# A decoder layer on one core: q's first zeros written by ScalarE, row maxima through other PSUM banks, w1 loaded third, all instruction orders rewritten

## The chip, the core and the metric

The kernel runs on one core of a Trainium2 chip. The core has five engines that run side by side and wait for each other by semaphores: TensorE (PE, matrix products), VectorE (DVE), ScalarE (ACT), GpSimd (POOL) and SyncE (SP, which here only issues DMA transfers). The metric is device microseconds (us) of one execution, fast when low.

## The reference

The layer works on `x` of 4 batches x 256 tokens x 256 channels, in float32:

```python
x = x + attn(layernorm(x), Wqkv, Wo)      # 16 heads of 16, rotary embedding, causal mask, softmax
x = x + xattn(layernorm(x), ctx, mask)    # scores against ctx, softmax over unmasked rows, weighted ctx
x = x + ffn(layernorm(x), gate, w1, w2, w3, sw1, sw2, sw3)
# ffn: 8 experts of 176 hidden units, the top 2 of each token weighted by softmax, and one shared expert of 352
#      hidden = silu(x @ w1) * (x @ w2);  y = hidden @ w3
```

The hidden units of all experts and of the shared one are laid side by side: 14 tiles of 128.

## The kernel before

The work is cut into named steps. A step is a short piece of one engine's program, `name.number`, and a table `ORDER` gives for each engine the order in which it runs its steps; nothing else sets the order. Every step begins with the semaphore waits that it needs, so an engine stands still at a step whose input is late, with all that is listed behind it.

The steps of a batch's attention, for batch b (0 to 3) and its two token tiles n = 2b and 2b + 1:

- `ln1.b` DVE takes mean and variance of x, POOL turns them into scale and shift, `ln1n.b` ACT normalises (two ACTIVATEs into `xn`), `xt.b` PE transposes and ACT copies to `xt_s`.
- `qk.n` PE multiplies by the q and k weights, DVE multiplies by the rotary tables (`rope_c`, `rope_s`), POOL adds (`rot`). `sh.n` ACT writes high parts of q and k into `stk` (two copies), POOL the low parts. `tr.4n` to `tr.4n+3` PE transposes `stk` into a PSUM bank, ACT copies out: two quarters of q to `q_t` (two copies each), two of k to `k_t` (one each).
- `v.b`, `vm.b` the values: PE product, then ACT and DVE by turns split them into three bf16 parts.
- `m.12b` to `m.12b+11` the row maxima: for each of 12 fills PE writes scores and the causal mask into a bank, DVE reduces it to `negm`. Fills 0 to 3 of a batch use its first token tile only, fills 4 to 11 need both. `mt.b` PE transposes the maxima, ACT copies them to `negm_t`, SP sends them by DMA into row 112 of `q_t`, where the score products pick them up.
- `s.12b` to `s.12b+11` scores, with ACT's exp; three of them make a group of four heads, `h.4b` to `h.4b+3`: ACT copies `prob` to float16 `prob_hi` (128x1536), POOL subtracts to get `prob_lo`. `pv` PE multiplies by the values, DVE adds up. Then `on`, `ot`, `wo` finish the attention; `ln2`, `t2`, `xs`, `pt`, `xc`, `ro` are the cross attention, `ln3`, `t3`, `lg`, `rk`, `ct` the norm and gate of the ffn.

`q_t` holds heads in pairs; the half of a pair's rows that belongs to the other head must be zero. `q_t` has two buffers, batch b uses b % 2. `zero.0` and `zero.1` are two DVE memsets (L592) over 64 rows each, both buffers at once.

The ffn: `w12.0` to `w12.6` split w1 in a high part (ACT copies) and a low part (POOL subtracts), `w12.7` to `w12.13` split w2 in the same way, `w3.0` to `w3.13` split w3. `up.0` to `up.27` (two groups of tokens x 14 tiles) PE multiplies by w1 and w2, ACT takes silu, DVE multiplies and, for expert tiles, multiplies by the gate weights `comb_b`, which SP broadcasts from DRAM in 18 transfers (`cb.0`, `cb.1`) after `ct` has written them there. `dn` multiplies by w3. `y.0`, `y.1` DVE adds, SP stores. `early.k` and `late.k` on PE are k products of zeros that fill gaps.

PSUM has eight banks. `ps_st` (3 and 4) takes the transposes of `tr` and, before, all row maxima; `ps_s` (5 and 6) takes the scores of `s`; `ps_x1` (0) the transposes of `xt` and the products of `v`.

SP issues loads in one queue, in the order of the code: x of batch 0, wqkv, cos, sin, x of batch 1, wo, gate, mask, x of batches 2 and 3, four context halves, w1, w2.

Of the kernel before, what the change touches and what calls it, by code (L numbers as in the profile page):

```python
# [5 lines left out]
ALU = mybir.AluOpType  # L6
ACT = mybir.ActivationFunctionType
AX = mybir.AxisListType
F32 = mybir.dt.float32
# [42 lines left out]
        ln1.0 mt.0 mt.1 ro.0 mt.2 w3.0 ct.0 mt.3 ro.1 ct.1 cb.0 ct.2 y.0 ct.3 cb.1 y.1  # L52
    """,
    "POOL": """
        ln1.0 ln1.1 tr.7 ln1.2 ln1.3 qk.0 w12.0 sh.0 qk.1 w12.1 sh.1 w12.2 qk.2 w12.3 w12.4 sh.2 qk.3 w12.5 sh.3
        w12.6 qk.4 qk.5 h.0 sh.4 h.1 h.2 sh.5 h.3 h.4 ln2.0 h.5 h.6 h.7 qk.6 sh.6 ln3.0 qk.7 sh.7 h.8 h.9 ln2.1 h.10
        w12.7 w12.8 w12.9 w12.10 h.11 w12.11 h.12 ln3.1 h.13 w12.12 w12.13 h.14 h.15 w3.0 w3.1 ln2.2 w3.2 w3.3 w3.4
# [3 lines left out]
        ln1n.0 xt.0 ln1n.1 w12.0 v.0 w12.1 w12.2 vm.0 w12.3 sh.0 ln1n.2 xt.1 w12.4 tr.0 sh.1 tr.1 tr.2 w12.5 w12.6  # L61
        tr.3 tr.4 sh.2 tr.5 tr.6 v.1 tr.7 vm.1 sh.3 mt.0 xt.2 tr.8 tr.9 ln1n.3 tr.10 tr.11 s.0 s.1 tr.12 tr.13 s.2
        tr.14 tr.15 s.3 s.4 h.0 s.5 sh.4 sh.5 h.1 s.6 s.7 s.8 h.2 s.9 s.10 mt.1 s.11 h.3 tr.16 tr.17 tr.18 tr.19
        tr.20 s.12 s.13 tr.21 tr.22 s.14 tr.23 ot.0 h.4 s.15 s.16 s.17 h.5 s.18 s.19 v.2 ln2n.0 s.20 t2.0 vm.2 s.21
        h.6 s.22 s.23 xt.3 h.7 xs.0 pt.0 sh.6 mt.2 tr.24 ln3n.0 tr.25 sh.7 tr.26 t3.0 s.24 tr.27 tr.28 s.25 lg.0
# [10 lines left out]
        zero.0 ln1.0 ln1.1 zero.1 ln1.2 ln1.3 qk.0 v.0 vm.0 qk.1 qk.2 qk.3 v.1 m.0 m.1 m.2 m.3 m.4 m.5 m.6 m.7 m.8
        m.9 m.10 m.11 vm.1 qk.4 qk.5 m.12 m.13 m.14 m.15 m.16 m.17 m.18 m.19 pv.0 m.20 m.21 m.22 m.23 pv.1 pv.2 pv.3
        on.0 m.24 wo.0 ln2.0 m.25 m.26 pv.4 m.27 m.28 m.29 v.2 m.30 vm.2 xs.0 m.31 m.32 m.33 pv.5 qk.6 m.34 m.35
        xc.0 pv.6 ro.0 ln3.0 qk.7 pv.7 on.1 t3.0 lg.0 rk.0 m.36 m.37 m.38 wo.1 ln2.1 m.39 m.40 v.3 m.41 m.42 m.43
        m.44 m.45 m.46 m.47 pv.8 vm.3 xs.1 pv.9 pv.10 xc.1 ro.1 ln3.1 pv.11 on.2 t3.1 pv.12 lg.1 rk.1 pv.13 up.0  # L80
# [938 lines left out]
```

## Time and profile before

| | |
|---|---|
| runs | 293.19 and 295.03 us, median 294.11 |
| profiled execution | 292.65 us, of which 291.2 us from the first instruction to the last (the span) |
| busy share of the span | PE 94%, PE weight loads 73%, ACT 60%, DVE 56%, POOL 41% |
| mean granted clock of TensorE | 0.988 of full speed |
| chain that ended last, by engine | PE 51%, POOL 13%, ACT 11%, DVE 8%, SP queue 6%, issue 5%, DMA 5% |

Busy shares are means over stages with different limits. The chain is followed back from the last instruction, at each step to what released it, so it passes through the engine that set the pace in each stretch. A busy PE is not PE at its peak, as its matmuls overlap.

### The profile page before, as it was taken

The page shows a single profiled execution, that of the slowest core. Times are in us where ns is not written, and L with a number is a line of the kernel's source. Part 1 is how long each engine was busy: PE and PEld are TensorE (multiplying, and loading weights), DVE is VectorE, ACT ScalarE, POOL GpSimd, SP SyncE. Part 2 cuts the span into 40 slices and gives each one's busy share as a digit, 9 for nine tenths or more (in the row PEclk, how much of TensorE's full clock was granted, in tenths as well). Part 3 has the DMA queues.
Part 4 walks back from the last instruction along what each step waited for, and adds up shares of the span by engine and source line. Part 5 has one row for each costly group of instructions (what it writes and reads, how often), then busy time and mean ns, then how long its engine had stood idle before and what let it go on. Part 6 is the DMA issues. An engine that isn't in the chain of part 4 may idle for free.

```text
span 291.2 us, 4956 instructions
## 1 busy us (share of the span) xinstructions
...
## 2 busy tenths in 40 slices
...
DMA packets 11880, 17.10 MB, mean 59 GB/s; under 512 B 1904, under 2 KB 8272, under 8 KB 11856
## 3 DMA queue, kind: packets, MB, share of 16 engines
...
## 4 chain that ended last, share of the span: by engine, by line
PE 51%; POOL 13%; ACT 11%; DVE 8%; SPq 6%; issue 5%; DMA 5%; POOLq 0%; DVEq 0%; ACTq 0%
PE bank L747 18%; PE bank L854 10%; POOL prob_lo L394 7%; PE bank L760 7%; SPq L270 6%; DMA comb_b<-comb_dram 4%; PE bank L905 3%; PE bank L800 2%; PE bank L754 2%; DVE negm L578 2%; POOL w_lo L400 2%; PE bank L824 2%; PE bank L779 2%; PE bank L786 1%; ACT k_t L491 1%
## 5 line engine op out<-in xcount | busy, mean ns | idle before, releaser
L394 POOL TENSOR_TENSOR prob_lo<-prob,prob_hi 128x1536 f16<-128x1536 f32 x16 | 49.8, 3120 | 18.6 <-ACT prob_hi L510 18.6
L747 PE MATMUL bank<-x_hi,w_hi 128*128 128x512 f32 x112 | 45.2, 404 | 0.5 <-DVE h_c L715 0.4
L747 PE MATMUL bank<-x_hi,w_lo 128*128 128x512 f32 x112 | 44.0, 393 | 0.0
L747 PE MATMUL bank<-x_lo,w_hi 128*128 128x512 f32 x112 | 43.8, 391 | 0.0
L545 ACT CAST h_hi<-h_c 128x512 fp32r<-128x512 f32 x28 | 17.3, 619 | 40.1 <-PE bank L854 25.3
L578 DVE TENSOR_REDUCE negm<-bank 128x2 f32<-128x512 f32 (+1 forms) x48 | 32.0, 688 | 9.5 <-PE bank L781 7.2
L854 PE MATMUL bank<-w_hi,h_hi 128*128 128x256 f32 x112 | 32.9, 293 | 0.1
L715 DVE TENSOR_TENSOR h_c<-bank,h_s 128x512 f32<-128x512 f32 x28 | 19.3, 689 | 24.0 <-PE bank L747 16.4
L854 PE MATMUL bank<-w_lo,h_hi 128*128 128x256 f32 x112 | 31.6, 283 | 0.0
L854 PE MATMUL bank<-w_hi,h_lo 128*128 128x256 f32 x112 | 31.6, 283 | 0.0
L729 DVE TENSOR_TENSOR h_lo<-h_c,h_hi 128x512 fp32r<-128x512 f32 x28 | 19.3, 690 | 21.7 <-ACT h_hi L545 21.5
L503 ACT ACTIVATE prob<-bank 128x512 f32<-128x512 f32 x48 | 27.3, 600 | 3.0 <-PE bank L804 2.2
L539 ACT ACTIVATE h_s<-bank 128x512 f32<-128x512 f32 x28 | 16.6, 596 | 18.9 <-PE bank L747 18.8
L760 PE MATMUL bank<-wqkv_s,xt_s 128*128 128x512 f32 (+1 forms) x64 | 24.8, 527 | 0.7 <-ACT xt_s L419 0.7
L747 PEld LDWEIGHTS bank<-x_hi,w_hi 128*128 128x128 f32 x112 | 21.1, 188 | 5.1 <-DVE h_c L715 0.8
L747 PEld LDWEIGHTS bank<-x_hi,w_lo 128*128 128x128 f32 x112 | 21.0, 188 | 4.9
L352 POOL TENSOR_SCALAR vare<-mv 128x2 f32<-128x2 f32 x12 | 3.3, 276 | 51.1 <-DVE mv L564 50.6
L747 PEld LDWEIGHTS bank<-x_lo,w_hi 128*128 128x128 f32 x112 | 21.0, 188 | 3.9
L510 ACT CAST prob_hi<-prob 128x1536 f16<-128x1536 f32 x16 | 23.6, 1476 | 0.4 <-PE bank L824 0.2
L800 PE MATMUL bank<-q_t,k_t 113*128 113x512 f32 (+1 forms) x64 | 23.1, 423 | 0.2
L864 PE MATMUL bank<-still 128*128 128x512 bf16 x73 | 21.0, 401 | 1.4 <-POOL still L339 1.4
L854 PEld LDWEIGHTS bank<-w_hi,h_hi 128*128 128x128 f32 x112 | 21.4, 191 | 1.0 <-DVE h_lo L729 0.5
...
## 6 DMA issues: line engine op xcount, KB each, us to landing
w_raw<-w SPq DMA_DIRECT2D x3, 1792.0 KB, 9.4
comb_b<-comb_dram SPq DMA_DIRECT2D x8, 256.0 KB, 4.6
res<-x SPq DMA_DIRECT2D x4, 256.0 KB, 5.6
ctxt_s<-ctx_t SPq DMA_DIRECT2D x4, 256.0 KB, 4.2
ctx_s<-ctx SPq DMA_DIRECT2D x4, 256.0 KB, 4.2
...
```

What stands on the lines that cost most here:

```text
L270: sp.dma_start(comb_b[p0:p0 + n, j, :], comb_dram[e:e + 1, g * GT:(g + 1) * GT].broadcast_to([n, GT]))\
L394: eng.tensor_tensor(prob_lo[:, b % 2], prob[:, b % 2], prob_hi[:, b % 2], ALU.subtract)\
L503: act.activation(prob[:, g % 2, i, :], ps_s[b % 2][:], ACT.Exp, scale=DH ** -0.5)\
L510: act.copy(prob_hi[:, b % 2], prob[:, b % 2]).then_inc(s["p_hi"], 1)
L578: dve.tensor_reduce(maxes, ps_st[n % 2][:].rearrange("p (r k) -> p r k", r=maxes.shape[-1]), AX.X, ALU.max, negate=True).then_inc(s["sm_ma ...
L715: ins = dve.tensor_tensor(h_c[:, m % 2], h2_bank[m % 2][:], h_s[:, m % 2], ALU.mult)
L729: dve.tensor_tensor(h_lo[:, m % 2], h_c[:, m % 2], h_hi[:, m % 2].bitcast(F32), ALU.subtract)\
L747: ins = pe.matmul(dst, a(k), c(k), start=(k == 0 and i == 0), stop=(k == kt - 1 and i == 2))
L760: ins = pe.matmul(dst, lhs(k), rhs(k), start=(k == 0), stop=(k == KC - 1))
L800: pe.matmul(ps_s[n % 2][:, c * w:(c + 1) * w], k_t[0:SHIFT + 1, b % 2, j, k0:k0 + P], q_t[0:SHIFT + 1, b % 2, j, :, k0:S], start=(c == 0), ...
L854: ins = pe.matmul(y_tile(t), a[:, m % 2, tok], c[:, j, :], start=(n == 0 and i == 0 and t % 2 == 0), stop=(n == FT - 1 and i == 2), skip_g ...
L864: pe.matmul(bk[:], still[:, 0:P], still[:], start=True, stop=True)
```

## The change

- SP: w1 is loaded right behind x of batch 1. Behind it follow gate, mask, x of batch 2, wo, x of batch 3, the contexts and w2.
- The zeros of `q_t`'s first buffer are written by ACT, ahead of all its steps, as two copies of a zero tile over 64 rows x 2048 elements. DVE's `zero.0` and `zero.1` now cover the second buffer only, half the size, and have a semaphore of their own, which the first fill of batch 1 waits for.
- Fills 0 to 3 of batch 0 go into `ps_s` instead of `ps_st`; the first of them waits for the four `tr` copies of the first token tile, the fifth for all eight.
- All five orders are rewritten.

```diff
+            sp.dma_start(w1_raw[:], w1.rearrange("(k p) n -> p k n", p=P)).then_inc(s["w1_in"], 16)
             for part, b in steps("SP"):
...
                 elif part == "ln1" and b == 0:
+                    sp.dma_start(gate_raw[:], gate.rearrange("(k p) n -> p k n", p=P)).then_inc(s["gate_in"], 16)
+                    sp.dma_start(mask_u8[:], mask[None, :, :].broadcast_to([P, B, S])).then_inc(s["mask_in"], 16)
                     load_x(2)
+                    sp.dma_start(wo_s[:], wo.rearrange("(k p) n -> p k n", p=P)).then_inc(s["wo_in"], 16)
                     load_x(3)
...
+            act.wait_ge(s["still_ok"], 1)
+            for i in range(2):
+                rows = slice(SLOT * i, SLOT * (i + 1))
+                act.copy(q_t[rows, 0, :, 1 - i, :], still[rows, None, 0:S].broadcast_to([SLOT, PAIRS, S]))\
+                    .then_inc(s["zero_ok"], 1)
...
-                    dve.memset(q_t[SLOT * b:SLOT * (b + 1), :, :, 1 - b, :].bitcast(F32), 0.0)\
-                        .then_inc(s["zero_ok"], 1)
+                    dve.memset(q_t[SLOT * b:SLOT * (b + 1), 1, :, 1 - b, :].bitcast(F32), 0.0)\
+                        .then_inc(s["zero1_ok"], 1)
...
+                bk = (ps_s if n < PAIRS // 2 else ps_st)[n % 2]
...
+                    if b == 0:
+
+                        pe.wait_ge(s["st_ok"], 4)
+                        pe.wait_ge(s["const"], 2)
+                        pe.wait_ge(s["zero_ok"], 2)
+                    elif b == PAIRS // 2:
+                        pe.wait_ge(s["st_ok"], 4 * NT)
```

Of the order, SP's line changes to `ln1.0 mt.0 mt.1 mt.2 ro.0 w3.0 ct.0 mt.3 ro.1 ct.1 cb.0 ct.2 ct.3 cb.1 y.0 y.1`: before, `y.0` stood ahead of `ct.3` and `cb.1`, and `ro.0` ahead of `mt.2`. Three places of the other engines follow, as rows of each program. Line numbers above L430 are larger by 6 to 14 in the changed kernel.

ACT at its start, up to the first step that follows `vm.0` (`xn` is ln1n, `xt_s` xt, `w_hi` w12, `v_st` v and vm). Before:

```order
L431 ACT_TABLE_LOAD
L431 ACTIVATE xn<-res,shift,rstd 128x256 [waits ln_rstd0]
L431 ACTIVATE xn<-res,shift,rstd 128x256
L419 COPY xt_s<-bank 128x512 [waits xnt_ps0]
L431 ACTIVATE xn<-res,shift,rstd 128x256 [waits xnt_ps0,ln_rstd0]
L431 ACTIVATE xn<-res,shift,rstd 128x256
L447 CAST w_hi<-w_raw 128x512 [waits w1_in]
L463 CAST v_st<-bank 128x32x16 [waits v_ps]
L447 CAST w_hi<-w_raw 128x512 x2
L467 CAST v_st<-bank 128x32x16 [waits v_mid]
L447 CAST w_hi<-w_raw 128x512
```

The same engine now:

```order
L438 ACT_TABLE_LOAD
L438 CAST q_t<-still 64x8x256 [waits still_ok]
L438 CAST q_t<-still 64x8x256
L431 ACTIVATE xn<-res,shift,rstd 128x256 [waits ln_rstd0]
L431 ACTIVATE xn<-res,shift,rstd 128x256
L419 COPY xt_s<-bank 128x512 [waits xnt_ps0]
L453 CAST w_hi<-w_raw 128x512 [waits w1_in]
L431 ACTIVATE xn<-res,shift,rstd 128x256 [waits xnt_ps0,ln_rstd0]
L431 ACTIVATE xn<-res,shift,rstd 128x256
L453 CAST w_hi<-w_raw 128x512
L469 CAST v_st<-bank 128x32x16 [waits v_ps]
L453 CAST w_hi<-w_raw 128x512 x2
```

Two zero copies stand ahead of the first normalisation, and the wait for w1 has moved ahead of the second one.

PE from `tr.7` to the fifth fill, `m.4` (rows `bank<-ident,stk` are tr, `bank<-k_t,q_t` with 128x128 are fills 0 to 3, with 128x256 fills 4 to 11). Before:

```order
L905 MATMUL bank<-ident,stk 128x128 [waits st_ok]
L905 MATMUL bank<-ident,stk 128x128 x3
L779 MATMUL bank<-k_t,q_t 128x128 [waits zero_ok,const,st_ok]
L779 MATMUL bank<-k_t,q_t 128x128 x3
L781 MATMUL bank<-causal_b,ident_b 128x512
L779 MATMUL bank<-k_t,q_t 128x128 x4
L781 MATMUL bank<-causal_b,ident_b 128x512
...
L786 MATMUL bank<-k_t,q_t 128x256 [waits sm_max]
```

The same engine now:

```order
L913 MATMUL bank<-ident,stk 128x128 [waits st_ok]
L913 MATMUL bank<-ident,stk 128x128 x3
L787 MATMUL bank<-k_t,q_t 128x128 [waits sm_max]
L787 MATMUL bank<-k_t,q_t 128x128 x3
L789 MATMUL bank<-causal_b,ident_b 128x512
L787 MATMUL bank<-k_t,q_t 128x128 [waits sm_max]
L787 MATMUL bank<-k_t,q_t 128x128 x3
L789 MATMUL bank<-causal_b,ident_b 128x512
L767 MATMUL bank<-wqkv_s,xt_s 128x256 [waits w_in,xn_hi_ok0]
L767 MATMUL bank<-wqkv_s,xt_s 128x256 x3
L794 MATMUL bank<-k_t,q_t 128x256 [waits sm_max,st_ok]
```

Only fills 2 and 3 stand here now (fills 0 and 1 have moved ahead of `tr.4`, behind `qk.2`), and the product `v.1` stands between them and the fifth fill; before it was ahead of `tr.3`.

ACT from the end of the second batch's exps to `sh.6` (`prob_hi` is h.7, `negm_t` mt.2, `xt_s` xt.3, `tail,xs_sum` xs.0, `tail_t` pt.0, `stk` sh.6). Before:

```order
L503 ACTIVATE prob<-bank 128x512 [waits p_lo,s_ps] x2
L419 COPY xt_s<-bank 128x512 [waits xnt_ps0]
L510 CAST prob_hi<-prob 128x1536 [waits o_ps,p_exp]
L519 ACTIVATE tail,xs_sum<-tail,xs_neg 128x256 [waits xs_ok]
L519 ACTIVATE tail,xs_sum<-tail,xs_neg 128x256
L523 COPY tail_t<-bank 128x512 [waits xpt_ps]
L477 CAST stk<-rot 128x32x16 [waits st_ps,rot_ok]
```

The same engine now:

```order
L509 ACTIVATE prob<-bank 128x512 [waits p_lo,s_ps] x2
L516 CAST prob_hi<-prob 128x1536 [waits o_ps,p_exp]
L502 CAST negm_t<-bank 16x256 [waits shift_ok,mt_ps]
L419 COPY xt_s<-bank 128x512 [waits xnt_ps0]
L525 ACTIVATE tail,xs_sum<-tail,xs_neg 128x256 [waits xs_ok]
L525 ACTIVATE tail,xs_sum<-tail,xs_neg 128x256
L529 COPY tail_t<-bank 128x512 [waits xpt_ps]
L483 CAST stk<-rot 128x32x16 [waits st_ps,rot_ok]
```

The copy of the maxima, `mt.2`, has come ahead of `sh.6` (before it stood behind it), and `xt.3` now stands behind h.7 and mt.2. Behind `sh.6` the scores `s.24` and `s.25` have come ahead of `tr.24`, and `w12.7` has come ahead of `h.8`: on ACT from behind `h.9`, on POOL from behind `h.10`.

## Rows read from the trace of the kernel before

**Rows 1.** Busy time by stage: stretch, its length, busy us, granted clock, DMA share, GB/s.

```profile
0.00:46.00 46.00, 35.81 (x154) 20.60 (x154) 27.92 (x50) 22.60 (x41) 28.38 (x52) 0.93 0.42 152
46.00:115.00 69.00, 66.98 (x562) 49.87 (x561) 39.14 (x89) 59.99 (x104) 38.12 (x28) 1.00 0.04 11
115.00:148.20 33.20, 31.98 (x307) 23.27 (x306) 21.29 (x51) 30.87 (x51) 31.20 (x22) 1.00 0.22 71
148.20:286.90 138.70, 137.12 (x826) 119.34 (x827) 73.31 (x157) 62.43 (x109) 22.36 (x32) 1.00 0.19 47
```

**Rows 2.** Pieces of the chain that ended last: start us, us, what.

```profile
3.28 0.90 issue
4.18 3.47 DVE q_t L592
...
116.33 6.20 POOL prob_lo L394 x2
```

**Rows 3.** Timeline of SP, DVE and ACT, start: start us, us, what, idle before it.

```profile
0.79 1.28 ACT L431 ACT_TABLE_LOAD   x1 [0.79 <-PEq L1013]
0.79 0.45 SPq L253 DMA_DIRECT2D res<-x  x1
...
7.58 0.68 DVE L561 BATCH_NORM_STATS2 stats<-res 128x6 f32<-128x256 f32 x2
...
10.28 1.09 ACT L431 ACTIVATE xn<-res,shift,rstd 128x256 f32<-128x256 f32 x2 [8.21 <-POOL shift L355]
...
18.53 0.62 ACT L447 CAST w_hi<-w_raw 128x512 fp32r<-128x512 f32 x1 [4.31 <-DMA w_raw<-w]
...
24.96 0.58 ACT L488 CAST q_t<-bank 64x512 fp32r<-64x512 f32 x1
...
35.04 0.60 ACT L491 CAST k_t<-bank 128x512 fp32r<-128x512 f32 x1
```

**Rows 4.** Transfers of the first 10 us: size of each, us from issue to landing.

```profile
res<-x SPq DMA_DIRECT2D x1, 256.0 KB, 2.8
...
w_raw<-w SPq DMA_DIRECT2D x1, 1792.0 KB, 9.4
```

**Rows 5.** Busy time by stretch of the loads; the last three columns matter.

```profile
0.00:5.50 5.50, 4.13 (x13) 1.62 (x14) 2.61 (x5) 1.28 (x1) 1.55 (x11) 1.00 0.62 183
5.50:8.60 3.10, 0.82 (x4) 0.19 (x2) 3.01 (x5) 0.00 (x0) 0.00 (x0) 1.00 0.97 309
8.60:14.30 5.70, 2.10 (x6) 1.22 (x7) 4.70 (x6) 2.67 (x5) 4.89 (x14) 0.70 1.03 363
14.30:18.50 4.20, 4.20 (x10) 2.39 (x9) 2.99 (x11) 0.00 (x0) 2.72 (x8) 0.59 1.03 430
```

**Rows 6.** Timeline of POOL: the mask step, start.

```profile
13.22 1.05 POOL L390 TENSOR_SCALAR mask_add<-mask_u 128x1024 bf16<-128x1024 uint8 x1
```

**Rows 7.** Timeline of PE: a product of `qk`, the fifth fill, `mt.0`.

```profile
24.88 1.88 PE L760 MATMUL bank<-wqkv_s,xt_s 128*128 128x512 f32 x4
...
39.05 0.50 PE L786 MATMUL bank<-k_t,q_t 112*128 112x256 f32 x2 [0.15 <-DVE negm L578]
...
45.34 0.39 PE L918 MATMUL bank<-ident,negm 128*16 128x128 f32 x2
```

**Rows 8.** Timeline, end of the attention: `ln3.1` on POOL, `up.0` on PE.

```profile
139.70 0.22 POOL L352 TENSOR_SCALAR vare<-mv 128x2 f32<-128x2 f32 x1
...
148.23 0.47 PE L747 MATMUL bank<-x_hi,w_hi 128*128 128x512 f32 x1 [0.17 <-issue]
```

**Rows 9.** Timeline of ACT and DVE: `h.7`, the last maxima of batch 2, `sh.6`.

```profile
93.72 1.47 ACT L510 CAST prob_hi<-prob 128x1536 f16<-128x1536 f32 x1 [0.16 <-PE bank L824]
...
97.10 1.28 DVE L578 TENSOR_REDUCE negm<-bank 128x2 f32<-128x512 f32 x2
...
99.64 0.62 ACT L477 CAST stk<-rot 128x512 fp32r<-128x512 f32 x1 [2.05 <-POOL rot L374]
```

**Rows 10.** Timeline of PE: `up.17`, after the second group's gate weights.

```profile
248.83 0.50 PE L747 MATMUL bank<-x_hi,w_hi 128*128 128x512 f32 x1 [0.36 <-DVE h_c L715]
```

More of the change, by code:

```diff
@@ L51 @@
     "SP": """
[L52 removed]
+        ln1.0 mt.0 mt.1 mt.2 ro.0 w3.0 ct.0 mt.3 ro.1 ct.1 cb.0 ct.2 ct.3 cb.1 y.0 y.1
     """,
     "POOL": """
[L55 to L57 removed]
+        ln1.0 ln1.1 tr.7 qk.0 ln1.2 sh.0 ln1.3 w12.0 qk.1 w12.1 sh.1 w12.2 qk.2 w12.3 w12.4 qk.3 w12.5 w12.6 sh.2
+        sh.3 qk.4 h.0 h.1 qk.5 sh.4 h.2 h.3 sh.5 h.4 ln2.0 h.5 h.6 h.7 qk.6 sh.6 ln3.0 qk.7 sh.7 w12.7 h.8 h.9 ln2.1
+        h.10 w12.8 w12.9 w12.10 w12.11 h.11 w12.12 h.12 ln3.1 h.13 w12.13 h.14 h.15 w3.0 w3.1 ln2.2 w3.2 w3.3 w3.4
         w3.5 w3.6 w3.7 w3.8 w3.9 w3.10 w3.11 w3.12 w3.13 ln3.2 ln2.3 ln3.3
@@ L60 @@
     "ACT": """
[L61 to L65, printed above, removed]
@@ L71 @@
-        xs.3 pt.3 up.11 dn.11 up.12 ln3n.3 dn.12 up.13 t3.3 dn.13 lg.3 up.14 ct.3 up.15 dn.14 dn.15 up.16 dn.16
-        up.17 up.18 dn.17 up.19 dn.18 up.20 dn.19 up.21 dn.20 dn.21 up.22 dn.22 up.23 up.24 up.25 dn.23 dn.24 up.26
-        dn.25 up.27 dn.26 dn.27
+        ln1n.0 xt.0 w12.0 ln1n.1 w12.1 v.0 w12.2 w12.3 vm.0 sh.0 w12.4 w12.5 w12.6 tr.0 tr.1 tr.2 xt.1 tr.3 sh.1
+        ln1n.2 tr.4 tr.5 sh.2 tr.6 tr.7 sh.3 v.1 mt.0 vm.1 tr.8 tr.9 tr.10 xt.2 tr.11 tr.12 s.0 tr.13 tr.14 s.1
+        tr.15 s.2 s.3 h.0 s.4 s.5 h.1 ln1n.3 s.6 s.7 sh.4 s.8 s.9 h.2 s.10 s.11 h.3 mt.1 sh.5 tr.16 tr.17 tr.18 s.12
@@ L75 @@
     "DVE": """
[L76 to L80, printed above, removed]
```

78 lines of the change are left out of this document (42 added, 36 removed).

## The prediction, made before the changed kernel ran

> **What bounds the kernel now.** I read the busy time by stage first, then the chain of waits, then the timeline of each engine at the places that the chain names. The stages [rows 1] show different limits. Up to 46 us no engine is full: ACT works 22.6 of 46 us. From 46 to 115 us ACT works 60.0 of 69 us and sets most of the pace. From 115 to 148 us POOL works 31.2 of 33.2 us, and the chain goes over to it at 116.3 us [rows 1, 2]. From `up.0` at 148.2 us PE works 137.1 of 138.7 us, so the ffn ends when PE has done its list. A gain at the start therefore reaches the end only if the later stages start earlier by as much and keep their length.
>
> The start is a row of waits. The chain passes DVE's first memset [rows 2]: the mean of x is only taken behind it, at 7.58 us, though x was issued at 0.79 us and took 2.8 us [rows 3, 4], so it lay there at 3.6 us. Later ACT stands 4.31 us for w1, which lands at 18.53 us, with the whole list behind it [rows 3].
>
> **The change, part by part.**
>
> *Zeros.* DVE's small memsets end at 3.3 us [rows 2] and x is there at 3.6 us, so `ln1.0` starts at about 3.7 us, 3.9 us earlier. The first normalisation follows 2.7 us behind, as before (7.58 to 10.28 [rows 3]), at 6.4 us. ACT's two zero copies: a copy of 512 elements takes 0.62 us [rows 3], one of 1536 takes 1.47 us [rows 9], which is 0.83 ns an element, so 2048 take 1.9 us and two 3.8 us. From the end of the table load at 2.1 us [rows 3] they end at 5.9 us, 0.5 us ahead of the normalisation, and cost nothing. They are bounded below by 0.62 us each and above by DVE's 3.47 us for twice the size [rows 2]; at 3.47 us the normalisation comes 2.6 us later, and the wait for w1 below still covers most of that. DVE's two half memsets, 1.74 us each, now stand ahead of `ln1.1`: even with the 0.9 us of idle ahead of each [rows 2] they end by 10.0 us, `ln1.1` by 10.9 us and POOL's part of it at 12.4 us.
>
> *w1 third.* The loads share the engines, so I go by bytes. x, wqkv, cos, sin and x of batch 1 are 1.34 MB; the first mean of batch 1 could be taken at 8.6 us, when 0.183 x 5.5 + 0.309 x 3.1 = 1.97 MB had moved. By the end of w1, 5.15 MB in order, 5.84 MB had moved [rows 5]. So a load is complete when some 0.65 MB more than its place in the order has moved. w1 now ends at 3.17 MB in order, so at 3.83 MB moved, 2.82 MB behind the 1.01 MB of 5.5 us. At 430 GB/s, the rate while the long rows of w1 and w2 moved, that is 6.6 us and 12.1 us; at 309, the rate of the short rows of x, 9.1 us and 14.6 us [rows 5]. I take 12.4 us, near the first, since most of these bytes are w1's own.
>
> *Behind w1.* Gate and mask land right behind it, at about 12.8 us, and POOL's mask step (1.05 us [rows 6]) stands ahead of the first rotation, which ends near 15.4 us; ACT's `sh.0` comes to it at 17.0 us, so it is hidden by 1.6 us. What is queued behind ACT's wait for w1 is `ln1n.1`, `v.0` and all that follows. From there ACT has eleven 512-element copies up to `tr.0` (seven w12, v, vm, two of sh) at some 0.57 us each (0.58 to 0.62 alone, less in a row) and the second normalisation, 1.1 us [rows 3]: 7.4 us. `tr.0` starts at 19.8 us instead of 24.96.
>
> *To the maxima.* From `tr.0` to the end of `tr.7` ACT needed 10.7 us (24.96 to 35.64 [rows 3]). Now PE has `qk.2` (1.88 us [rows 7]) and fills 0 and 1 (1.2 us) ahead of `tr.4`, and ACT has `xt.1` and `ln1n.2` there in place of two w12 and `v.1`: I count 11.9 us, so 31.7 us. Fills 2 and 3 (1.2 us) and `v.1` (1.9 us, as qk) stand on PE behind `tr.7`'s transposes, done at 30.6 us, so the fifth fill starts at 33.7 us. From it to `mt.0` it took 45.34 - 39.05 = 6.3 us [rows 7], DVE's eight reductions. So `mt.0` at 40.0 us: **5.3 us earlier**. The early fills alone would have brought 3.4 us (35.64 to 39.05 [rows 3, 7]); `v.1` gives 1.9 us of that back.
>
> *Middle.* Between `mt.0` and `h.8` ACT's list is the old one plus `vm.1`, which was done before `mt.0`, and `w12.7`, which was done after `h.8`: 2 x 0.6 us. I keep the rest of the order's effect at zero: **1.2 us lost**, `h.8` 4.1 us earlier.
>
> *End of the attention.* POOL loses `w12.7` from its full stretch. I give nothing for it: `up.0` hangs on `ln3.1` (POOL at 139.70, PE 8.5 us later [rows 8]), and ahead of `ln3.1` POOL still has five h and five w12, as before. What follows `ln3.1` on POOL ends earlier, but PE reads it well after.
>
> *ffn.* PE's list is the same. `y.0`'s stores no longer stand ahead of `ct.3` and `cb.1` on SP, so the second gate weights land about 1 us earlier, and the wait of 0.36 us on PE behind them goes [rows 10]: **0.4 us gained**. DVE's `y.0` is later, and no transfer that PE waits for is behind it.
>
> **Sum.** 5.3 - 1.2 + 0.4 = 4.5 us. The profiled execution took 292.65 us, 1.45 us more than its span, and would take 288.1 us. It is the fastest of three (293.19 and 295.03 are the others, mean 293.6); I take the sum from the mean: **289.1 us**, 1.5% less. Telling a change from none takes about 2% here, 5.9 us.
>
> **Rivals.**
>
> *A, faster: the new order also closes gaps in the middle.* ACT stands 9.0 of 69 us between 46 and 115 us [rows 1]. If a third of it goes, 3.0 us, the sum is 7.5 us and the time 286.1 us. For it: ACT has the exps of `h.0` and `h.1` back to back now, with `sh.4` and `sh.5` behind them, so POOL gets its first subtractions sooner. Against it: `sh.5` and `mt.1` now stand between `h.3` and `tr.16`, so the second batch's transposes wait for 1.4 us more of ACT.
>
> *B, slower: `sh.6` waits behind `mt.2`.* ACT's and PE's `mt.2` now stand ahead of `xt.3`, and `qk.6`, its rotation and `sh.6` all follow from `xt.3`. Before, the last maxima of batch 2 ended at 98.4 us, 4.7 us behind the start of `h.7` [rows 9]. If they still end so late, `mt.2` copies at 98.8 us of the old time, `xt.3` ends at 99.7 us, and `qk.6` (1.9 us), the rotary products on DVE behind the cross attention's coefficients (1.8 us) and POOL's sum (1.3 us) put `sh.6` at 104.7 us instead of 99.64 [rows 9], 5.1 us later; `v.2`'s subtraction, 0.7 us, now ahead of the last three maxima, makes it 5.8 us. That is 293.6 - 4.5 + 5.8 = 294.9 us. It decides once the last maximum ends more than about 3 us behind the start of `h.7`. Against it: DVE takes the maxima of batch 2 almost in one row now, so I expect the last of them before `h.7`.
>
> *C: w1 lands late.* At 363 GB/s, the rate of 8.6 to 14.3 us, it lands at 13.3 us, the sum is 3.6 us and the time 290.0 us; at 309 GB/s it lands at 14.6 us, and the time is 291.3 us [rows 5]. For it: x of batch 2 and the mask move in short rows beside w1. Against it: 430 GB/s were held for 4.2 us [rows 5]. The Trainium skill, DMA: Bandwidth & Descriptors, section Specifications, gives about 358 GB/s as the limit of HBM for one core, which would be this rival, with w1 at 13.4 us; the trace, with its 430 GB/s, does not agree with it.
>
> *D: nothing is gained at the start.* If w1's long rows hold the mask back until 19 us, the first rotation, the low parts and `tr.0` come 5.9 us behind it, no earlier than 24.96 us, and only the 0.4 us of the ffn is left: 293.2 us. w1 alone took 9.4 us from its issue [rows 4] behind a longer queue, so I give it little.
>
> **Chances.** Forecast 0.40, A 0.36, C 0.15, B 0.06, D 0.03. The range goes from 285.2 us (A with a sum of 8.4 us) to 291.3 us (C at its worst); what lies outside is the rest of A, B and D. Faster by over 2%: A, 0.36. Within 2%: the forecast, C, D and most of B, 0.62. Slower by over 2%: 0.02, from B with still later maxima.
>
> **What would show it.** The first normalisation near 6.4 us; ACT's first w12 near 12.4 us, with a DMA as its releaser; `tr.0` near 19.8 us; `mt.0` near 40 us; `h.8` on ACT 4.1 us earlier than before; `up.0` near 144 us; PE busy for 137 us from there. I am wrong at the start if w1 lands past 13.5 us, or if the first rotation comes after ACT is ready for it; in the middle if `sh.6` waits for POOL by more than the 2.05 us of before [rows 9], or if `h.8` has moved by another amount than `mt.0` less 1.2 us; in the ffn if PE stands for more than the 1.6 us of before [rows 1].

## The result, and the profile after

The changed kernel took **287.09 us** (median of 11 runs, 285.63 to 289.68); the kernel before, beside it on the same chip, 294.97 us (median of 10, 292.48 to 299.51). The ratio is 0.977, with a 95% interval of 0.973 to 0.982: faster; whether by more or by less than the 2% that the chances of the prediction go by is not settled. The forecast was 289.1 us, its range 285.2 to 291.3. The profiled execution of the changed kernel took 285.63 us, its span is 284.2 us; before, 292.65 and 291.2 us: 7.0 us less.

In some executions, whatever the kernel, the granted clock falls to half for some microseconds and the stages there are longer: the ratios are of the fast executions alone, and such stages behind `mt.0` are marked with a star below and not compared.

To see where the 7.0 us arose, cut both traces at the same four events: `mt.0` on PE, `h.8` on ACT, `up.0` on PE, the last add on DVE. Columns as in [rows 1]. Before:

```profile
0.00:45.34 45.34, 35.16 (x150) 20.31 (x151) 27.38 (x50) 22.36 (x40) 28.38 (x52) 0.92 0.43 155
45.34:114.79 69.45, 67.43 (x563) 49.96 (x563) 39.69 (x90) 60.02 (x103) 38.12 (x28) 1.00 0.04 10
114.79:148.23 33.44, 32.19 (x309) 23.50 (x307) 21.32 (x51) 31.11 (x52) 31.23 (x22) 1.00 0.22 71
148.23:286.89 138.66, 137.11 (x826) 119.30 (x827) 73.27 (x156) 62.40 (x109) 22.33 (x32) 1.00 0.19 47
```

The changed kernel:

```profile
0.00:38.50 38.50, 32.82 (x151) 19.22 (x152) 23.05 (x49) 25.80 (x41) 28.25 (x52) 1.00 0.52 182
38.50:108.22 69.72, 66.03 (x559) 49.41 (x559) 39.40 (x90) 60.65 (x105) 39.38 (x29) 1.00 0.04 10
108.22:142.15 33.93, 31.69 (x305) 23.28 (x303) 22.43 (x55) 30.80 (x52) 30.07 (x21) 1.00 0.21 71
142.15:279.90 137.75, 136.59 (x826) 119.28 (x827) 73.35 (x155) 62.61 (x109) 21.82 (x32) 1.00 0.17 47
```

Start −6.84 us (forecast −5.3), middle +0.27 (+1.2), end of the attention +0.49 (0), ffn −0.91 (−0.4). The start is the whole gain, and its granted clock is 1.00 where it was 0.92. The rows of the start that answer to [rows 3, 6, 7], from the timelines of the changed kernel:

```profile
3.71 0.75 DVE L567 BATCH_NORM_STATS2 stats<-res 128x6 f32<-128x256 f32 x2 [0.44 <-DMA res<-x]
6.49 1.09 ACT L431 ACTIVATE xn<-res,shift,rstd 128x256 f32<-128x256 f32 x2 [0.59 <-POOL shift L355]
11.36 0.62 ACT L453 CAST w_hi<-w_raw 128x512 fp32r<-128x512 f32 x1 [2.39 <-DMA w_raw<-w]
13.00 1.05 POOL L390 TENSOR_SCALAR mask_add<-mask_u 128x1024 bf16<-128x1024 uint8 x1 [0.65 <-DMA mask_u<-mask]
14.13 1.27 POOL L374 TENSOR_TENSOR rot<-rope_c,rope_s 128x512 f32<-128x512 f32 x1
18.52 1.09 PE L913 MATMUL bank<-ident,stk 128*128 128x128 f32 x8 [1.58 <-POOL stk L384]
19.22 0.58 ACT L494 CAST q_t<-bank 64x512 fp32r<-64x512 f32 x1 [0.71 <-PE bank L913]
30.62 1.89 PE L767 MATMUL bank<-wqkv_s,xt_s 128*128 128x256 f32 x8
32.16 0.59 PE L794 MATMUL bank<-k_t,q_t 112*128 112x256 f32 x2
32.91 5.53 DVE L585 TENSOR_REDUCE negm<-bank 128x2 f32<-128x512 f32 x8 [1.40 <-PE bank L796]
38.50 0.39 PE L932 MATMUL bank<-ident,negm 128*16 128x128 f32 x2
```

From top to bottom: the first mean waits only for x; the first normalisation is 3.8 us earlier than in [rows 3]; ACT still waits for w1, now until 11.36 us; POOL waits for the mask, and the first rotation stands behind that step; `tr.0` on PE waits for POOL's low parts, not for ACT. Between the fourth fill and the fifth, `v.1` (30.62) runs on PE, and DVE stands 1.40 us for the fifth (32.91).

### The profile page after: what moved, and what is told of

The parts are those of the page before. It is cut to its first block, busy times and chain, and to the rows that moved or that the text cites. A ratio compares the mean times of both kernels' runs of the same rounds, so it can differ in the third digit from the quotient of the medians.

```text
span 284.2 us, 4943 instructions
## 1 busy us (share of the span) xinstructions
PE 267.8 (94%) x1841; PEld 211.7 (74%) x1841; DVE 159.7 (56%) x349; ACT 179.9 (63%) x304; POOL 119.5 (42%) x133
## 4 chain that ended last, share of the span: by engine, by line
PE 68%; POOL 9%; ACT 6%; DVE 5%; DMA 4%; issue 3%; SPq 3%; DVEq 0%; ACTq 0%; POOLq 0%
PE bank L754 25%; PE bank L767 11%; PE bank L862 11%; PE bank L913 4%; POOL prob_lo L394 3%; SPq L270 3%; PE bank L808 3%; PE bank L787 2%; PE bank L794 2%; PE bank L832 2%; PE bank L761 2%; DMA comb_b<-comb_dram 2%; POOL w_lo L400 2%; ACT q_t L494 2%; PE bank L812 2%
## 5 line engine op out<-in xcount | busy, mean ns | idle before, releaser
L754 PE MATMUL bank<-x_hi,w_hi 128*128 128x512 f32 x112 | 45.5, 406 | 1.3 <-DVE h_c L722 0.8
L767 PE MATMUL bank<-wqkv_s,xt_s 128*128 128x512 f32 (+1 forms) x64 | 22.7, 492 | 1.2 <-ACT xt_s L419 1.1
L352 POOL TENSOR_SCALAR vare<-mv 128x2 f32<-128x2 f32 x12 | 2.6, 219 | 48.4 <-DVE mv L570 47.9
L913 PE MATMUL bank<-ident,stk 128*128 128x128 f32 x128 | 18.6, 279 | 4.5 <-POOL stk L384 2.9
L913 PEld LDWEIGHTS bank<-ident,stk 128*128 128x128 f32 x128 | 14.1, 141 | 11.0 <-POOL stk L384 3.9
```

The lines of the kernel that those rows point to most:

```text
L754: ins = pe.matmul(dst, a(k), c(k), start=(k == 0 and i == 0), stop=(k == kt - 1 and i == 2))
L767: ins = pe.matmul(dst, lhs(k), rhs(k), start=(k == 0), stop=(k == KC - 1))
L913: ins = pe.transpose(ps_st[c % 2][:, j * P:(j + 1) * P], stk[:, n % 2, h:h + 2, :].bitcast(F32).rearrange("p h r -> p (h r)"), ident[:])
```

## The experiments

My theory after the result: all of the gain is made in the start, by three waits that lie beside or behind each other (zeros, w1, fills), and the new order behind `mt.0` is worth nothing. The rivals: the gain comes from the order behind `mt.0`; or one of the three does nothing.

All kernels are the changed one with the edit named. Events in us from the span's start; then the stages from `mt.0` to `h.8`, to `up.0`, to the last add; the median of the runs; the ratio to the kernel before on the same chip with its 95% interval.

| kernel | `mt.0` | middle | end of att. | ffn | runs | ratio |
|---|---|---|---|---|---|---|
| before | 45.34 | 69.45 | 33.44 | 138.66 | | 1 |
| changed | 38.50 | 69.72 | 33.93 | 137.75 | 287.09 | 0.977 (0.973 to 0.982) |
| w1_late | 45.37 | 69.75 | 33.91 | 138.45 | 292.54 | 0.996 (0.993 to 0.999) |
| zeros_dve | 42.77 | 70.17 | 33.91 | 138.27 | 292.56 | 0.996 (0.992 to 0.999) |
| zeros_warm | 40.76 | 71.38* | 36.89* | 137.65 | 288.22 | 0.982 (0.972 to 0.992) |
| fills_late | 40.28 | 70.25* | 34.39* | 137.97 | 288.50 | 0.982 (0.975 to 0.990) |
| mid_old | 38.48 | 71.45 | 33.78 | 137.94 | 289.23 | 0.985 (0.977 to 0.994) |
| rot_first | 37.58 | 69.74 | 33.93 | 137.94 | 284.51 | 0.970 (0.958 to 0.982) |
| v1_late | 38.98 | 72.08* | 36.79* | 137.84 | 287.72 | 0.979 (0.969 to 0.990) |
| rot_v1 | 37.17 | 69.72 | 33.90 | 137.58 | 285.49 | 0.973 (0.961 to 0.985) |
| start_a | 36.28 | 71.04* | 36.86* | 137.58 | 286.62 | 0.970 (0.958 to 0.981) |
| start_b | 35.84 | 70.28 | 34.22* | 138.20* | 284.82 | 0.968 (0.960 to 0.975) |
| start_d | 36.23 | 70.81* | 34.56* | 137.31 | 284.50 | 0.971 (0.966 to 0.975) |
| ffn_old | 39.28 | 69.77 | 34.15* | 141.64* | 290.47 | 0.986 (0.978 to 0.995) |

The medians come from several chips; compare kernels by their ratios. By these only w1_late and zeros_dve are clear of the changed kernel; the rest of the argument rests on events of one profile each. How far such an event moves by itself: mid_old and ffn_old have the changed kernel's start, and their `mt.0` is at 38.48 and 39.28 us, with ACT's first copy of w1 at 11.20 and 12.07 us.

### w1_late: only w1's place undone

```diff
-            sp.dma_start(w1_raw[:], ...)      # behind load_x(1)
                     load_ctx(1)
+                    sp.dma_start(w1_raw[:], ...)
```

> The changed kernel with one thing undone: w1 is loaded behind the context again, ahead of w2; all orders stay. Theory S (the gain is made in the start, and w1 is its largest piece): w1 lands near 18.5 us, as it did in the kernel before, ACT's first w12 starts there instead of at 11.36 us, the first normalisation stays at 6.5 us; from w12.0 to the first copy of tr.0 ACT needs 7.4 to 7.9 us, so tr.0 on ACT at 26.2 us instead of 19.22, mt.0 at 45.5 us instead of 38.50, the time 7 us above the changed kernel's, near 294. Rival M (the gain comes from the new order behind mt.0): mt.0 late by 7 us, but the stages behind it shorter than in the kernel before, the time 3 us or more below the kernel before. Rival H (ACT's later list hides w1): mt.0 less than 3 us later, time within 3 us of the changed kernel's.

ACT and PE in its timeline, and a window (the granted clock stands third from the end):

```profile
18.11 0.62 ACT L453 CAST w_hi<-w_raw 128x512 fp32r<-128x512 f32 x1 [9.07 <-DMA w_raw<-w]
24.33 1.97 PE L913 MATMUL bank<-ident,stk 128*128 128x128 f32 x8 [7.31 <-POOL stk L384]
...
20.00:40.00 20.00, 15.45 (x80) 12.41 (x83) 8.88 (x20) 16.71 (x32) 15.38 (x18) 0.76 0.03 14
```

As theory S had it: w1 at 18.11 us, `mt.0` at 45.37 (45.5 expected). With w1 late, the zeros and the early fills together bring **nothing** at `mt.0` (45.34 before): ACT stands 9.07 us instead of 4.31 [rows 3], with the second normalisation, `v.0` and `sh.0` behind it. The zeros bring nothing as early as `tr.0` (PE at 24.33 us, before 24.01). Behind it the clock hides what the early fills bring: PE stood 7.31 us, the granted clock was 0.50 from 20 to 29 us, and the eight transposes took 1.97 us instead of 1.09. From `tr.0` to `mt.0` it took 21.04 us, in the changed kernel 19.98, in the one before 21.33. So 1.06 of the 6.87 us that w1's late place costs came behind `tr.0`, with the clock, and that `mt.0` met the 45.5 us was partly luck.

### zeros_dve and zeros_warm: only the zeros undone, and then PE's clock kept up

```diff
-        ln1.0 zero.0 zero.1 ln1.1 ...                 # DVE
+        zero.0 ln1.0 ln1.1 zero.1 ...                 # both buffers at once; ACT's two copies are gone
# zeros_warm, besides:
-            idle_products(ps_tail, 16)
+            idle_products(ps_tail, 32)
```

> The changed kernel with one thing undone: DVE writes all zeros of q again, a memset of both buffers ahead of the first mean of x and another behind the second mean; ACT writes none. Theory S: first normalisation at 10.3 us instead of 6.49, the first transposes 3.8 us later; w1 lands at 11.4 us as before the edit and is no longer what ACT waits for; the first rotation hangs on qk.0 (9.03 to 12.8 us), DVE's rotary products and POOL: rot.0 ends near 18 us instead of 15.4, tr.0 on ACT near 21.8 us (2.6 later), mt.0 near 41 us, time 2.5 us above the changed kernel's. Rival H (w1's landing at 11.4 us covers the zeros, so that they never mattered once w1 set the start): tr.0 and mt.0 less than 0.8 us later.

> The kernel with DVE's zeros (zeros_dve) and one thing more: PE runs 32 instead of 16 products of zeros at its beginning, so that it works until about 11.1 us instead of 7.35 and does not stand 4.18 us for the first normalisation. Theory P (of the 4.3 us that DVE's zeros cost at mt.0, a good part is PE's clock, which the rows show at 0.60 and 0.68 of full from 9 to 19 us, after PE has stood): xt.0 takes 0.63 us instead of 1.09, the sixteen products of qk.0, v.0 and qk.1 take 5.6 us instead of 7.08, DVE's first rotary product comes at 15.0 instead of 16.92 us, tr.0 on ACT at 21.6 instead of 23.48 and mt.0 at 40.9 instead of 42.77 us. Rival Z (the later mean of x alone costs the 4.3 us, another wait takes the place of the clock): mt.0 within 0.5 us of 42.77.

PE in zeros_dve, and its windows (the granted clock stands third from the end):

```profile
11.53 1.09 PE L755 MATMUL bank<-ident,xn 128*128 128x128 f32 x4 [4.18 <-ACT xn L431]
13.29 7.08 PE L761 MATMUL bank<-wqkv_s,xt_s 128*128 128x512 f32 x16 [0.68 <-ACT xt_s L419]
...
9.00:12.00 3.00, 0.47 (x3) 0.51 (x4) 2.06 (x4) 1.09 (x2) 2.67 (x8) 0.60 0.67 236
12.00:19.00 7.00, 6.32 (x17) 3.43 (x16) 3.89 (x7) 3.03 (x6) 2.60 (x7) 0.68 1.05 375
```

PE in zeros_warm:

```profile
11.52 0.63 PE L755 MATMUL bank<-ident,xn 128*128 128x128 f32 x4 [1.31 <-ACT xn L431]
12.82 5.55 PE L761 MATMUL bank<-wqkv_s,xt_s 128*128 128x512 f32 x16 [0.68 <-ACT xt_s L419]
```

For zeros_dve I expected `mt.0` 2.5 us later; it came 4.27 us later. What I had left out is the clock: PE stood 4.18 us, the granted clock fell, and the transposes and the sixteen products took 0.46 + 1.53 = 1.99 us more than at the full clock. zeros_warm puts the late mean and the full clock together, and `mt.0` comes 2.01 us earlier (42.77 to 40.76; 40.9 expected). So of the 4.27 us that the zeros are worth, **2.0 are PE's clock**. Sixteen more products of zeros bring the ratio from 0.996 to 0.982; the two intervals touch at 0.992.

The two undone parts do not add up: 6.87 us for w1, 4.27 for the zeros, 6.84 for everything together. They are waits on two paths that meet at `sh.0`: ACT comes to it behind w1, and it needs the first rotation, which starts at 18.36 us in zeros_dve and at 13.64 us in w1_late. The longer path decides, and only both changes together open the way.

### fills_late: only the early fills undone

```diff
-        ... qk.2 m.0 m.1 tr.4 tr.5 qk.3 tr.6 tr.7 m.2 m.3 v.1 m.4 ...      # PE
+        ... qk.2 tr.4 tr.5 qk.3 tr.6 tr.7 v.1 m.0 m.1 m.2 m.3 m.4 ...
# and the first fill waits for all eight tr copies; DVE does m.0 and m.1 behind qk.3
```

> The changed kernel with one thing undone: the first four fills wait for all eight transposes' copies again and stand on PE behind tr.7 and v.1 (banks as in the changed kernel). Theory S (they are what shortens the way from tr.7 to mt.0): tr.4 comes up to 1.1 us earlier, since two fills no longer stand ahead of it, tr.7's last copy on ACT near 30.0 us instead of 31.07; then twelve fills in a row, paced by DVE's reductions: v.1 to 31.3 us, four reductions of 0.66 us behind it, eight of 0.69: mt.0 near 40.2 us, 1.7 us later, time 1.7 us higher. The prediction's own figure for the pair (early fills 3.4 us, v.1 gives back 1.9) would make it 1.5 us. Rival (the early fills cost PE ahead of tr.4 as much as they save behind tr.7): mt.0 within 0.5 us of 38.50.

`mt.0` at 40.28 us, 1.78 us later (1.7 expected): the pair of early fills and `v.1` behind them is worth that.

### mid_old: the old order behind mt.0

```diff
-        <steps of the change behind mt.0 (PE, ACT), vm.1 (DVE), sh.3 (POOL), and its SP list>
+        <those of the kernel before>
```

> The changed kernel with the old order of every engine behind mt.0 (PE, ACT), vm.1 (DVE) and sh.3 (POOL), and the old order of SP; everything up to mt.0 as in the changed kernel. Theory S (the new order behind mt.0 is worth little; the changed kernel's stages behind mt.0 are +0.27, +0.49 and -0.91 us against the kernel before, -0.15 in sum): mt.0 at 38.5 us, mt.0 to h.8 69.5 us, h.8 to up.0 33.4 us, up.0 to the end 138.7 us, time within 1 us of the changed kernel's, and the wait of 1.02 us ahead of t3.2 on PE is back. Rival M (the new order closes gaps that an earlier start would otherwise open): the middle is 2 us or more longer than 69.72 us and the time 2 us or more higher. Rival L (the prediction's price for vm.1 and w12.7 on ACT): the middle, which has vm.1 behind mt.0 but w12.7 behind h.8 again, is 0.6 us shorter than 69.72.

The middle is 1.73 us longer than in the changed kernel, against theory S, if short of rival M's 2 us. ACT shows the largest piece:

```profile
41.30 0.58 ACT L419 COPY xt_s<-bank 128x512 f32<-128x512 f32 x1 [1.54 <-PE bank L761]
```

`xt.2` needs `vm.1`, which the new start leaves until after `mt.0`. In the old order `xt.2` is ACT's next step, so ACT stands 1.54 us (0.57 us in the kernel before, where `vm.1` was done earlier); the new order puts three `tr` steps ahead of it. No run moved `xt.2` alone. The order of the middle earns no time against the kernel before; it **pays for what the start put off**. The ffn, with the old lists, took 137.94 us against 137.75.

### rot_first and start_a: what now sets the start

```diff
-        ln1.0 ln1.1 tr.7 qk.0 ln1.2 sh.0 ln1.3 w12.0 qk.1 ...                    # POOL
+        ln1.0 ln1.1 qk.0 sh.0 qk.1 ln1.2 w12.0 sh.1 w12.1 qk.2 tr.7 ln1.3 ...
-        ... w12.1 v.0 w12.2 w12.3 vm.0 sh.0 w12.4 w12.5 w12.6 tr.0 ...           # ACT
+        ... w12.1 v.0 sh.0 w12.2 vm.0 w12.3 tr.0 ... v.1 w12.4 w12.5 w12.6 mt.0
# and on PE, ahead of tr.0: early.11 becomes early.8
# start_a, besides, on DVE:
-        ... qk.0 ln1.2 v.0 qk.1 ln1.3 vm.0 qk.2 ...
+        ... qk.0 v.0 qk.1 vm.0 ln1.2 ln1.3 qk.2 ...
```

> The changed kernel with the start's lists on POOL and ACT put another way: on POOL the first rotation and its low parts stand ahead of the gate's split and the mask step (tr.7) and ahead of the third mean; on ACT sh.0 stands ahead of w12.2, and w12.4 to w12.6 stand in the wait before mt.0; three products of zeros fewer ahead of tr.0 on PE. Theory R (in the changed kernel w1 no longer sets the start: the mask step on POOL, 13.00 to 14.05 us, holds rot.0, and the rest of POOL's list holds the low parts): rot.0 starts near 13.1 us instead of 14.13, the low parts end near 16.5 us instead of 18.47, tr.0 on PE near 16.6 instead of 18.52, mt.0 near 36.6 instead of 38.50, the time 1.9 us under the changed kernel's. Rival W (w1's landing at 11.36 us and ACT's list behind it set tr.0): tr.0 and mt.0 within 0.5 us of the changed kernel's.

> rot_first with one thing more: DVE's third and fourth mean of x (ln1.2, ln1.3) stand behind vm.0 instead of ahead of v.0 and vm.0. In rot_first and rot_v1 DVE stood up to 1.88 us at ln1.2 for x of batch 2, with v.0, the second rotary product and vm.0 behind it, and PE stood 1.24 and 1.70 us for vm.0 ahead of xt.1. Theory D (that wait now sets xt.1, qk.2 and so the second half of the transposes): xt.1 directly behind tr.1, ACT's wait of 0.59 to 0.82 us ahead of tr.2 goes, mt.0 0.7 us earlier than in rot_first, near 36.8 us. Rival (POOL's list sets the second half): mt.0 within 0.3 us of 37.58.

POOL and PE in rot_first:

```profile
12.59 1.27 POOL L374 TENSOR_TENSOR rot<-rope_c,rope_s 128x512 f32<-128x512 f32 x1 [0.66 <-DVE rope_s L625]
15.55 0.74 POOL L381 TENSOR_TENSOR stk<-rot,stk 128x256 fp32r<-128x256 f32 x1 [1.70 <-ACT stk L483]
17.03 1.09 PE L913 MATMUL bank<-ident,stk 128*128 128x128 f32 x8 [0.69 <-POOL stk L384]
19.37 0.63 PE L761 MATMUL bank<-ident,xn 128*128 128x128 f32 x4 [1.24 <-DVE v_st L610]
```

In this execution w1 landed late, at 12.35 us, and still `tr.0` came at 17.03 us instead of 18.52: in the changed kernel not w1 set `tr.0`, but POOL's steps ahead of the low parts. In the five profiles with its start list and w1 third (changed, fills_late, mid_old, v1_late, ffn_old), `tr.0` starts 5.52 to 5.55 us behind POOL's mask step. With that out of the way w1 is next: in rot_first POOL stands 1.70 us for ACT's `sh.0`, and `tr.0` starts 4.68 us behind ACT's first copy of w1, in start_a 4.69. In rot_v1, start_b and start_d, with w1 at 11.24 us or earlier, it starts 3.58 or 3.59 us behind the first rotation. `mt.0` came 0.92 us earlier, not 1.9, since a new wait stood next: 1.24 us for `vm.0`, which DVE does behind the mean of x of batch 2. start_a takes that out of the way: `mt.0` at 36.28, 1.3 us earlier, of which 0.73 stand already at `tr.0`, as w1 landed 0.74 us earlier, at 11.61 us; the rest, 0.57, is near the 0.7 expected. Rival W falls for the changed kernel.

### v1_late, rot_v1 and start_b: where v.1 may stand

```diff
-        ... m.2 m.3 v.1 m.4 m.5 early.2 m.6 m.7 m.8 ... m.11 early.3 mt.0    # PE
+        ... m.2 m.3 m.4 m.5 early.2 m.6 m.7 v.1 m.8 ... m.11 early.3 mt.0    # v1_late; rot_v1 with rot_first
+        ... m.2 m.3 m.4 m.5 early.2 m.6 ... m.11 v.1 mt.0                    # start_b, with start_a
# start_b besides, on ACT: v.1 behind w12.6 instead of ahead of w12.4
```

> The changed kernel with v.1 on PE moved from ahead of m.4 to behind m.7. The prediction let v.1 (1.9 us on PE) give back 1.9 us of what the early fills bring. Theory F (it gives back less, as m.4 must also wait for tr.7's last copy on ACT, which ends at 31.07 us): m.4 near 31.1 us instead of 32.16, mt.0 near 37.4 instead of 38.50, 1.1 us earlier, the time 1.1 us lower. Rival G (the full 1.9 us): mt.0 near 36.6. Rival N (DVE's reductions set mt.0, or v.1 is then late for vm.1 and xt.2): mt.0 earlier, but the stage behind it longer by as much, time unchanged.

> The edits of rot_first and v1_late together. Theory (two waits one behind the other on one path): mt.0 near 35.5 us, 3.0 earlier than in the changed kernel, and the time near 284.1 us, 3.0 us under it, if the stages behind mt.0 keep their length (69.7, 33.9 and 137.8 us). Rival (the middle cannot start earlier, since POOL still has the low parts of w12 to do and sh.2 is late for tr.8): mt.0 earlier, the middle longer, the time within 1 us of the changed kernel's.

> start_a with v.1 moved on PE to directly ahead of mt.0, behind all twelve fills, where three products of zeros stood. In v1_late, with v.1 between m.7 and m.8, DVE's wait of 1.40 us came back ahead of m.8. Theory V (v.1 takes 1.54 us of PE in which DVE runs out of filled banks, wherever it stands between the fills; only behind the last fill DVE still has reductions to do meanwhile): no wait of DVE over 0.5 us among the last eight reductions, mt.0 0.8 us earlier than in start_a, near 36.0 us. Rival (v.1 is then late for vm.1 and xt.2): mt.0 earlier, but the stage from mt.0 to h.8 longer than 69.72 us by as much or more.

DVE's last reductions in v1_late:

```profile
32.12 2.71 DVE L585 TENSOR_REDUCE negm<-bank 128x2 f32<-128x512 f32 x4 [0.28 <-PE bank L796]
36.22 2.70 DVE L585 TENSOR_REDUCE negm<-bank 128x2 f32<-128x512 f32 x4 [1.40 <-PE bank L796]
```

and in start_b:

```profile
29.48 5.53 DVE L585 TENSOR_REDUCE negm<-bank 128x2 f32<-128x512 f32 x8 [0.28 <-PE bank L796]
```

All three theories on v1_late failed: `mt.0` did not come earlier at all. The 1.40 us of DVE moved from ahead of the fifth fill to ahead of the ninth, with the same length, since the fills have two banks, and PE can be no more than two fills ahead of DVE. rot_v1's `mt.0`, 0.41 us ahead of rot_first's, can come from w1, which landed 1.28 us earlier there. Only behind the last fill (start_b) does the wait go. But `mt.0` gains just 0.44 us on start_a, and the middle is 70.28 us, 0.5 us longer than in rot_first: `v.1` is then late for `xt.2`. Its cost is moved about, not removed.

### start_d: all edits of the start, and the first two fills behind tr.5

```diff
-        ... qk.2 m.0 m.1 tr.4 tr.5 qk.3 ...      # PE, from start_b
+        ... qk.2 tr.4 tr.5 m.0 m.1 qk.3 ...
```

> start_b with the first two fills on PE behind tr.4 and tr.5 instead of ahead of them: all the edits of the start together. In start_b ACT stood 1.26 us ahead of tr.4's copies, while PE did qk.2 and those two fills (1.66 us from 21.83 to 23.49), and the low parts that tr.4 needs were ready at 22.86 us. Theory (tr.4 sets the second half of ACT's copies): tr.4 on PE near 22.9 us, ACT's wait about 0.7 us, mt.0 near 35.3 us instead of 35.84, the time 3 us or more under the changed kernel's 287.1, near 284. Rival (the third and fourth fills or qk.3, now later, take the place of the wait): mt.0 within 0.3 us of 35.84 or later.

```profile
22.78 1.09 PE L913 MATMUL bank<-ident,stk 128*128 128x128 f32 x8 [0.51 <-POOL stk L384]
...
29.22 0.47 PE L794 MATMUL bank<-k_t,q_t 112*128 112x256 f32 x2 [0.24 <-DVE negm L585]
```

`tr.4` moved as expected, `mt.0` did not (36.23): the fifth fill now waits for DVE's reductions of the third and fourth, which `qk.3` has put off. The rival holds. All six runs, 283.95 to 284.79 us, lie below the fastest of the changed kernel's eleven (285.63), but in another set of runs, and the intervals of the two ratios overlap. rot_first alone has the same median. By the spans of single profiles it is less, 282.6 to 283.4 us (rot_v1, start_b, start_d, rot_first) against 284.2. So these kernels are probably faster than the changed one, by 1 to 2.5 us; how much is not settled, nor that anything beyond rot_first adds to it.

### ffn_old: the case that the prediction costed

```diff
-        <PE, ACT, DVE of the change from up.0 on>
+        <those of the kernel before, but y.0 on DVE behind up.16; SP as changed: ct.3 cb.1 y.0>
```

> The changed kernel with the old lists of PE, ACT and DVE from up.0 on, but y.0 where the change put it (on DVE behind up.16, on SP behind cb.1). It is the case that the prediction costed: PE's list as before, the stores of y.0 out of the way of ct.3 and cb.1. Theory Y (the stores did hold the second gate weights up; in the changed kernel PE still waits 0.82 us at up.17 because its own list has moved: ct.3 stands behind up.15, and only up.16 and dn.13 lie between it and up.17, where before up.15, up.16, dn.14 and dn.15 did): the wait at up.17 is 0, the wait of about 1 us ahead of t3.2 is back or not as chance has it (the start's order decides), the ffn from up.0 to the last add 137.5 us or less against 137.75. Rival O (the gate weights came as late as ever, and the stores cost nothing): PE waits 0.36 to 0.4 us at up.17, as in the kernel before and in mid_old.

PE's waits in the ffn (us in total, times, longest), ffn_old, the three largest:

```profile
PE bank L862 <- DVE res L744: 1.8, 1, 1.8
PE bank L761 <- ACT tail L431: 1.7, 1, 1.7
PE bank L862 <- DVE h_lo L736: 0.3, 1, 0.3
```

The same in the kernel before:

```profile
PE bank L754 <- ACT tail L431: 1.0, 1, 1.0
PE bank L747 <- DVE h_c L715: 0.4, 1, 0.4
```

and in the changed kernel:

```profile
PE bank L754 <- DVE h_c L722: 0.8, 1, 0.8
...
PE bank L862 <- DVE h_lo L736: 0.3, 1, 0.3
```

The wait at `up.17` (on `h_c`) is gone, as theory Y said. But a wait of 1.8 us for `y.0` itself has come: `dn.14` needs the banks that `y.0` reads, and stands where it stood. From `up.0` to the last add it is 141.64 us, 3.9 more than in the changed kernel: 2.7 us are PE's waits (3.8 against 1.1), the rest goes with a granted clock of 0.91 from 140 to 160 us.

## Why the prediction was right or wrong

**The start's two waits, w1 and the zeros, were the right ones; one cover in it and its size were off, and the steps behind it mostly missed, by less.** Of the 2.5 us between the profiled execution (285.63 us) and the sum made on its like (288.1), the start gave 1.5, the middle 0.9, the ffn 0.5, and the end of the attention took 0.5 back. The time lay inside the range; the gain was forecast at 4.5 us and measured at 7.0. By the prediction's steps:

- *Zeros.* `ln1.0` at 3.71 us (3.7 forecast), the normalisation at 6.49 (6.4), ACT's two copies 3.82 us for both, done at 5.90 (3.8 and 5.9). Right; but that the earlier `xt.0` also finds PE at its full clock was no step of mine, and zeros_warm shows it to be half of what the zeros are worth.
- *w1.* 11.36 us instead of 12.4: mis-sized. The rates of the changed kernel, columns as in [rows 5]:

```profile
0.00:5.50 5.50, 4.13 (x11) 1.55 (x12) 2.69 (x9) 4.68 (x3) 2.13 (x13) 1.00 0.68 207
5.50:8.60 3.10, 2.03 (x11) 0.85 (x9) 2.62 (x2) 1.70 (x4) 1.52 (x6) 1.00 1.06 410
8.60:11.30 2.70, 2.27 (x7) 1.27 (x8) 1.71 (x6) 0.37 (x1) 0.94 (x2) 1.00 0.97 322
```

 By 11.3 us 0.207 x 5.5 + 0.410 x 3.1 + 0.322 x 2.7 = 3.28 MB had moved, just 0.11 MB more than w1's place in the order, not 0.65: that lead, read from loads with others behind them, did not carry over. The rate from 5.5 us was 369 GB/s, less than my 430. Two errors of opposite sign. The Trainium skill, DMA: Bandwidth & Descriptors, section Specifications, has about 358 GB/s as HBM's limit for one core; the mean of this stretch is near it, and the 410 GB/s of its first part are over it, so as a limit the trace does not agree. Across the profiles with w1 third and ACT waiting for it, its first copy started between 11.07 (rot_v1) and 13.20 us (zeros_warm), so 12.4 us is within what happens, and so is nearly C's 13.3.
- *Mask and rotation hidden by 1.6 us.* Wrong. The rotation ended at 15.40 us, as forecast, but ACT was at `sh.0` at 15.82, not 17.0, and `ln1.2` stood between it and the low parts on POOL. `tr.0` waited for POOL, and came at 19.22 on ACT instead of 19.8. The cover was gone; rot_first, which moves POOL's mask step and `ln1.2` and three ACT steps from ahead of the first `stk`, brings `tr.0` on PE 1.5 us earlier, with w1 1 us later.
- *To the maxima.* From `tr.0` to the last copy of `tr.7` 11.85 us (11.9), from the fifth fill to `mt.0` 6.34 us (6.3): right. Fifth fill 32.16 (33.7): 1.1 us of that by the earlier transposes, the rest by PE's shorter list behind them. That `v.1` gives back 1.9 us: DVE's wait for it is 1.40 us.
- *Middle, 1.2 us lost.* Measured 0.27. ACT has two instructions more and works 0.63 us more (60.65 against 60.02), but my "rest of the order's effect at zero" failed: mid_old shows 1.73 us between the two orders. I had read `vm.1` as work moved; it is also what `xt.2` waits for.
- *End of the attention, 0.* Measured +0.49. I let `up.0` hang on `ln3.1`. In the changed kernel it hangs on the last exp:

```profile
142.15 0.47 PE L754 MATMUL bank<-x_hi,w_hi 128*128 128x512 f32 x1 [0.46 <-ACT prob L509]
```

 PE's `s.47` now stands behind `pv.13`, but that is not enough as a cause: mid_old has the old order there, `up.0` waits 0.39 us for the same exp, and its stage took 33.78 us, 0.34 more than before. The cause stays open.

- *ffn, 0.4 us gained, "PE's list is the same".* That step failed. The stores did get out of the way: from `ct.3`'s transposes on PE to the issue of the gate weights' first transfer it took 231.76 − 229.96 = 1.8 us before, and 224.65 − 223.85 = 0.8 us now (SP before, then after):

```profile
229.90 1.82 SPq L316 DMA_DIRECT2D out<-res  x4
231.76 0.35 SPq L302 DMA_DIRECT2D comb_dram<-comb_t  x1
```

```profile
224.65 0.26 SPq L302 DMA_DIRECT2D comb_dram<-comb_t  x1
```

 But PE's list has the same steps in another order: `ct.3` now has only `up.16` and `dn.13` between it and `up.17`, where `up.15`, `up.16`, `dn.14` and `dn.15` were. So PE waits 0.82 us there instead of 0.36 [rows 10]. What went is the wait of 1.0 us ahead of `t3.2`, which I had not named; but in mid_old, with the old lists, it is only 0.30 us, so that the new lists took it away is not shown. And "`y.0` is later, and no transfer that PE waits for is behind it" looked at transfers alone: ffn_old shows that PE waits for `y.0`'s adds if `dn.14` keeps its place. The 0.91 us as a whole I leave open: with the lists of the change and no star the ffn took 137.31 to 138.45 us, and with the old ones in mid_old 137.94.

**The rivals.** A's time (286.1) was nearly met, but not its mechanism: ACT still stands 9.1 of 69.7 us in the middle. B did not come: `sh.6` waits less for POOL than in [rows 9].

```profile
93.70 0.62 ACT L483 CAST stk<-rot 128x512 fp32r<-128x512 f32 x1 [1.76 <-POOL rot L374]
```

C and D were excluded in this execution by w1 at 11.36 and the mask at 13.00 us.
